# Linear attention in 256-token units with folded biases and a PSUM state; recurrence on 512 columns

**Profiler page.** How to read it: one execution, slowest core, us unless ns; L and a number is a source line. 1 busy time by engine, 2 the same in 40 slices (tenths; PEclk the granted TensorE clock), 3 DMA queues, 4 the chain that set the end, 5 groups by cost and what they waited for, 6 DMA issues and landing times. The chain is left out here.

```text
span 2029.5 us, 64530 instructions
## 1 busy us (share of the span) xinstructions
PE 1923.1 (95%) x20434; PEld 1672.5 (82%) x20434; DVE 1677.6 (83%) x5427; ACT 1465.6 (72%) x3774; POOL 1290.2 (64%) x1760
## 2 busy tenths in 40 slices
PE   4999999999999997999999999999999995699997
PEld 2888888888888886899999999999999993466664
DVE  7888888888888885799999999999999992355554
ACT  3777777777777775799999999999999981122221
POOL 3888888888888885444544444444444445577772
PEclk9999999999999999899999999999999996899998
DMA  4343434443434322122222222222222212366663
GB/s 137 106 110 106 109 108 110 106 112 104 113 103 111 94 78 73 38 62 62 59 61 61 59 62 60 59 63 59 59 63 59 59 51 63 109 199 199 187 210 110
DMA packets 228620, 190.53 MB, mean 94 GB/s; under 512 B 19264, under 2 KB 187552, under 8 KB 228448
## 3 DMA queue, kind: packets, MB, share of 16 engines
q1 hardware_dynamic: 228448, 188.22, 33.3%
HBM read 111.08 MB, written 77.07 MB: 93 GB/s over the span
## 5 line engine op out<-in xcount | busy, mean ns | idle before, releaser
L830 POOL TENSOR_SCALAR la_spread<-la_mv 112x4 f32<-112x4 f32 x231 | 54.6, 236 | 388.5 <-DVE la_mv L916 388.1
L536 POOL TENSOR_TENSOR wa_prob<-wa_prob,wa_peak 128x784 f32<-128x784 f32 x128 | 194.5, 1520 | 118.4 <-DVE wa_peak L425 118.4
L788 ACT ACTIVATE la_raised<-k_psum,la_bqk 128x224 f32<-128x224 f32 x448 | 200.6, 448 | 73.9 <-PE k_psum L682 73.9
L838 POOL TENSOR_TENSOR la_ln<-la_spread,k_exponent 112x4 f32<-112x4 f32 x231 | 239.5, 1037 | 1.8 <-ACT la_u L771 0.3
L1274 ACT ACTIVATE main_y<-k_psum,sc_cols 128x448 f32<-128x448 f32 x112 | 70.9, 633 | 209.1 <-PE k_psum L1215 209.1
L682 PE MATMUL k_psum<-la_uT,la_wt 128*128 128x224 f32 x896 | 211.2, 358 | 0.0
L771 ACT ACTIVATE la_u<-la_xc,la_ln 112x128 f32<-112x128 f32 x448 | 201.1, 515 | 13.3 <-POOL la_ln L842 13.2
L805 ACT ACTIVATE la_u<-la_tn,la_ln 112x128 f32<-112x128 f32 x448 | 201.0, 515 | 10.2 <-POOL la_ln L842 10.2
L543 POOL TENSOR_TENSOR wa_prob<-wa_prob,wa_inv 128x784 f32<-128x784 f32 x128 | 194.8, 1522 | 10.1 <-DVE wa_inv L389 10.1
L789 ACT ACTIVATE la_positive<-k_psum,la_bqk 128x224 f32<-128x224 f32 x448 | 200.8, 448 | 0.0
L417 DVE TENSOR_TENSOR wa_prob<-k_psum,wa_bias 128x784 f32<-128x784 f32 x128 | 124.9, 976 | 83.1 <-PE k_psum L272 83.1
(11 more groups left out here) (147 smaller groups left out, 5879.2 us busy)
## 6 DMA issues: line engine op xcount, KB each, us to landing
wa_xw<-in_x_tok SPq DMA_DIRECT2D x128, 224.0 KB, 2.7
wa_xT<-in_x_cm SPq DMA_DIRECT2D x128, 196.0 KB, 2.5
la_xc<-x SPq DMA_DIRECT2D x224, 112.0 KB, 2.0
t<-la_tn SPq DMA_DIRECT2D x224, 112.0 KB, 2.0
main_tb<-t SPq DMA_DIRECT2D x28, 896.0 KB, 6.0
out<-main_ob SPq DMA_DIRECT2D x28, 896.0 KB, 7.6
x<-wa_y SPq DMA_DIRECT2D x128, 112.0 KB
x<-wa_y SPq DMA_DIRECT2D x128, 56.0 KB
```

The source lines that it names most:

```text
L536: nc.gpsimd.tensor_tensor(s, s, peak[:, k % S, :].unsqueeze(2).broadcast_to([128, PAIRS * HEADS, WIN]), ALU.subtract).then_inc(lowered, 1)
L788: nc.scalar.activation(raised[:, k, j, :], src, ACT.Exp, bias=bqk[:, j:j + 1])
L838: nc.gpsimd.tensor_tensor(rstd, spread[:, :], exponent[0:CH, 0:4], ALU.pow).then_inc(rooted, 1)
```

**Starting point.**

| what | value |
|---|---|
| median time before | 2030.41 us (2029.79 to 2030.71) |
| the profiled execution: its time / its span | 2031.14 us / 2029.5 us |
| PE, DVE, ACT, POOL busy over the span | 95%, 83%, 72%, 64% |
| linear attention, 890 to 1590 us: PE / DVE / ACT / POOL busy | 700.0 / 679.6 / 644.8 / 342.0 us |
| scan, 1850 to 1900 us: PE / DVE / ACT / POOL busy | 50.0 / 28.0 / 13.7 / 39.2 us |
| first main load: wait of GpSimd for it | 20.2 us |
| blocks loaded and stored in the main scan | 28 of each, 896 KB, landing after 6.0 and 7.6 us |

**Task.**

```python
t = _to_tokens(x)
t = t + _L1_attn_ref(_ln_t(t), W, b)
t = t + _L1_ffn_ref(_ln_t(t), W, V, gamma, beta)

def _L1_attn_ref(x, W, b):
    q, k, v = split(x @ W.T + b)
    q, k = elu(q) + 1, elu(k) + 1
    kv_cum, k_cum = cumsum(k v^T over t), cumsum(k over t)
    return (q . kv_cum) / (q . k_cum + 1e-6)

def _L1_ffn_ref(x, W, V, gamma, beta):
    Wx = x @ W.T, normalised over all B*T tokens, times gamma plus beta
    y_t = sigmoid(Wx_t + y_(t-1) @ V.T)      # y_(-1) = 0
    return all y_t
```

**Change tried.** Linear attention takes all tokens as one row of 392 chunks of 128 tokens, in 196 units of two chunks; a chunk that straddles two images is treated apart (a block mask, half of the rows for the state). The biases are folded into the weights, with one added to u. The elu branch becomes one Exp over 512 columns and one VectorE instruction that reads q and k from PSUM. The state accumulates in its PSUM bank and ScalarE copies it out after every chunk. VectorE does the first normalisation, and ScalarE the evacuation of the values. The second normalisation is a scaling only; its centring moves into the FFN weights. The scan takes 32 segments of 98 steps for each image, 512 columns; its main blocks hold 7 steps and those of the warm-up 6, and GpSimd only scales. The table of scales goes to its new layout through DRAM. All loops of both stages are unrolled.

```diff
-CH = 112
-NC2 = B * NCH // 2
-COLS = B * NCH
-SB = 4
+SEGP = 128
+SEGS = 32
+STEPS = T // SEGS
+COLS = B * SEGS
 # linear attention: VectorE
+    link(nc.vector.tensor_scalar(bias[:, 0:2 * C], bias[:, 0:2 * C], 1.0, None, ALU.add))
+    link(nc.vector.tensor_tensor(fold[:, :], bias[:, :], b_u[:, 0:3 * C], ALU.subtract))
+    nc.vector.scalar_tensor_tensor(wt[:, :], fold[:, :], 1.0 / C, raw[:, :], ALU.mult, ALU.add)
+    def normalise(n):
+        nc.vector.tensor_scalar(u[:, n % S, a, :], xc[:, n % XS, a, :], mv[:, n % S, 0, a, 0:1],
+                                rstd[:, n % S, a:a + 1], ALU.subtract, ALU.mult)
-    nc.vector.scalar_tensor_tensor(fqk[:, k], raised[:, k], 1.0, positive[:, k], ALU.min, ALU.add)
+    nc.vector.scalar_tensor_tensor(fqk[:, n % S].rearrange("p j c -> p (j c)"), b_qk[:, :], 1.0, raised[:, n % S, :],
+                                   ALU.max, ALU.min)
-    nc.vector.tensor_scalar(state[:, k, 0, :], carried[:, :], on, None, ALU.mult)
-    nc.vector.scalar_tensor_tensor(state[:, k, 1, :], carried[:, :], on, b_kv[:, 0:E], ALU.mult, ALU.add)
-    nc.vector.tensor_tensor(carried[:, :], b_kv[:, E:2 * E], state[:, k, 1, :], ALU.add)
-    nc.vector.tensor_tensor(ve[:, k, :, 0:C], b_v[0:CH, 0:2 * C]..., bv[:, :]..., ALU.add)
 # linear attention: ScalarE
-    nc.scalar.activation(u[:, k, a, :], xc[:, kx, a, :], ACT.Identity, bias=..., scale=...)
-    for j in range(2):
-        nc.scalar.activation(raised[:, k, j, :], src, ACT.Exp, bias=bqk[:, j:j + 1])
-        last = nc.scalar.activation(positive[:, k, j, :], src, ACT.Relu, bias=bqk[:, j:j + 1])
+    nc.scalar.activation(raised[:, n % S, :], b_qk[:, :], ACT.Exp, bias=minus_one[:, 0:1])
+    nc.scalar.activation(ve[:, n % S, :, 0:C], b_v[:, 0:2 * C]..., ACT.Copy)
+    nc.scalar.activation(state[:, (c + 1) % S, :], b_kv[:, 0:E], ACT.Copy)
+    nc.scalar.activation(u2[:, n % S, a, 0:C], tn[:, n % XS, a, :], ACT.Copy, scale=rstd[:, row, 2 + a:3 + a])
 # linear attention: order of one TensorE step
     queries_and_keys(n)
     turn_keys(n - 1)
     turn_tokens(n + 1)
+    outer(n - 2, 0)
     numerators(n - 3)
     moments(n - 8)
-    outer(n - 2)
+    outer(n - 2, 1)
     values(n + 1)
     scores(n)
 # recurrence
+    sp.dma_start(flat.rearrange("(g c p) -> c g p", g=4, p=128), turned[:, :, :])
+    sp.dma_start(rstd[:, :, :], flat.rearrange("(g p s) -> p g s", g=NG, s=STEPS))
-    scan(nc, t2, None, CH - WARM, ..., "warm")
+    scan(nc, t2, None, STEPS - WARM, 6, ..., "warm")
-    scan(nc, t2, out, 0, ..., "main")
+    scan(nc, t2, out, 0, 7, ..., "main")
 # scan: GpSimd
     nc.gpsimd.tensor_tensor(ub, src, rstd..., ALU.mult)
-    nc.gpsimd.tensor_tensor(ub[:, k], ub[:, k], shift..., ALU.add)
```

More of the change, by code:

```diff
@@ L620, in linear_attention, with rows, begins, splits @@
         k_turned, k_out = sem("la_k_turned"), sem("la_k_out")
-        kv_ready, moved, advanced = sem("la_kv_ready"), sem("la_moved"), sem("la_advanced")
+        kv_ready, kept = sem("la_kv_ready"), sem("la_kept")
         num_ready, den_ready, den_inv, attended = sem("la_num_ready"), sem("la_den_ready"), sem("la_den_inv"), sem("la_attended")
[L623 to L631, removed]
+        scaled, counted, gram_done = sem("la_scaled"), sem("la_counted"), sem("la_gram_done")
+        def rows(dram, n):
+            return dram.rearrange("b t c -> (b t) c")[n * 2 * P:(n + 1) * 2 * P, :].rearrange("(a p) c -> p a c", p=P)
+        def begins(c):
+            return (c * P) % T == 0
+        def splits(c):
+            return (c * P) // T != (c * P + P - 1) // T
+        def ends(c):
+            return ((c + 1) * P) % T == 0
+        def outers(c):
+            return sum(not ends(i) for i in range(c))
+        steps = range(-4, UNITS + 9)
         with nc.Block() as block:
@@ L635, in _ @@
             def _(sp):
[L636 to L643, removed]
+                sp.dma_start(raw[:, :], attn_wt).then_inc(consts, 16)
@@ L644, in load @@
+                sp.dma_start(bias[:, :], bass.AP(attn_b.tensor, 0, [[0, 128], [1, 3 * C]])).then_inc(consts, 16)
+                sp.dma_start(masks[:, :, :].rearrange("p a b -> p (a b)"), masks_d).then_inc(consts, 16)
+                def load(n):
+                    if not inside(n, UNITS):
                         return
                     at_least(sp, attended, n - XS + 1)
-                    sp.dma_start(xc[:, k], chunks(x1, n)).then_inc(loaded[k], 16)
-                def store(n, k):
-                    if not inside(n, NC2):
+                    sp.dma_start(xc[:, n % XS], rows(x1, n)).then_inc(loaded[n % XS], 16)
@@ L650, in store @@
+                def store(n):
+                    if not inside(n, UNITS):
                         return
                     sp.wait_ge(attended, n + 1)
[L652 to L657, removed]
+                    sp.dma_start(rows(t2, n), tn[:, n % XS]).then_inc(stored[n % XS], 16)
@@ L658, in _ @@
+                for n in steps:
+                    load(n + 4)
+                    store(n - 4)
                 for k in range(XS):
-                    sp.wait_ge(stored[k], NC2 // XS * 16)
+                    sp.wait_ge(stored[k], len(range(k, UNITS, XS)) * 16)
             @block.tensor
             def _(pe):
-                pe.wait_ge(consts, 80)
+                pe.wait_ge(consts, 48)
                 pe.wait_ge(prep, 1)
-                nc.tensor.matmul(b_gram[:, 0:E], zero[:, 0:C], zero[:, C:C + E], start=True, stop=False, skip_group_check=True)
@@ L711, in scores, with outer @@
                     for a in range(2):
-                        c = slice(a * CH, (a + 1) * CH)
-                        mm = nc.tensor.matmul(b_at[0:CH, c], fqk[:, k, 1, c], fqk[:, k, 0, c],
-                                              start=True, stop=True)
+                        c = slice(a * P, (a + 1) * P)
+                        mm = nc.tensor.matmul(b_at[:, c], fqk[:, n % S, 1, c], fqk[:, n % S, 0, c], start=True, stop=True)
                     mm.then_inc(a_ready, 1)
-                def outer(n, k):
-                    if not inside(n, NC2):
+                def outer(n, a):
+                    c = 2 * n + a
+                    if not inside(n, UNITS) or ends(c):
@@ L720, in outer @@
                         return
[L721 to L729, removed]
+                    if a == 0:
+                        pe.wait_ge(k_out, n + 1)
+                        pe.wait_ge(v_out, n + 1)
@@ L730, in numerators @@
+                    at_least(pe, kept, outers(c))
+                    part = slice(64, P) if splits(c) else slice(0, P)
+                    fresh = begins(c) or splits(c)
+                    nc.tensor.matmul(b_kv[:, 0:E], kt[part, n % S, a, :], ve[part, n % S, a, :], start=fresh, stop=True,
+                                     skip_group_check=True).then_inc(kv_ready, 1)
+                def numerators(n):
+                    if not inside(n, UNITS):
                         return
                     pe.wait_ge(a_out, n + 1)
-                    pe.wait_ge(advanced, n + 1)
+                    pe.wait_ge(v_out, n + 1)
@@ new lines, in numerators @@
+                        mm = nc.tensor.matmul(b_num[:, a * E:(a + 1) * E], aT[:, n % S, a, :], ve[:, n % S, a, :],
+                                              start=True, stop=begins(c), skip_group_check=True)
+                        if not begins(c):
+                            p = 64 if splits(c) else P
+                            mm = nc.tensor.matmul(b_num[0:p, a * E:(a + 1) * E], fqk[:, n % S, 0, a * P:a * P + p], state[:, c % S, :],
+                                                  start=False, stop=True, skip_group_check=True)
@@ L747, in moments @@
                     mm.then_inc(counted, 1)
[L749 to L755, removed]
-                    values(n + 1, (k + 1) % S)
-                    scores(n, k % S)
-                pipeline(pe, step, **run)
+                pe.wait_ge(folded, 1)
@@ L760, in _ @@
+                for n in steps:
+                    queries_and_keys(n)
+                    turn_keys(n - 1)
+                    turn_tokens(n + 1)
+                    outer(n - 2, 0)
+                    numerators(n - 3)
+                    moments(n - 8)
+                    outer(n - 2, 1)
+                    values(n + 1)
+                    scores(n)
             @block.scalar
             def _(act):
-                act.wait_ge(consts, 80)
-                def normalise(n, kx):
-                    if not inside(n, NC2):
-                        return
-                    k = kx % S
-                    act.wait_ge(shifted, n + 1)
-                    act.wait_ge(loaded[kx], (n // XS + 1) * 16)
-                    for a in range(2):
-                        last = nc.scalar.activation(u[:, k, a, :], xc[:, kx, a, :], ACT.Identity, bias=ln[:, k, 1, 0, a:a + 1],
-                                                    scale=ln[:, k, 0, 0, a:a + 1])
-                    last.then_inc(normed, 1)
```

(145 more changed lines are left out.)

435 lines of the change are left out of this document (186 added, 249 removed).

**Effect.** The kernel now needs 2.5% less time.

The changed kernel takes 1978.8 us (median of four runs, 1977.04 to 1979.41) against 2030.1 us for the kernel before on the same chip: a ratio of 0.9747, 95% interval 0.973 to 0.9764.

The account below looks back on a forecast made before the run. The prediction took TensorE to bound both changed stages, linear attention and the scan. From 2030 us it took 67 for columns, added 8 for the scores' wait and 5 for the recurrence: 1976 us, range 1950 to 2003.

Parts of the forecast that it names:

- attention, columns: Linear attention: 224 units of 3.79 us (849 us) become 196 of about 3.99 us (782 us), 67 us less.
- attention, scores' wait: Linear attention: scores wait for the combined features; 0.04 us allowed for each unit, 8 us more.
- recurrence: The scan: steps save 6 us, but larger blocks, set-up and warm-up cost more; net 5 us more.
- first step: Linear attention and scan: TensorE bounds both, so relief of VectorE and ScalarE alone buys almost nothing.
- The size of the unit: Linear attention: projections, scores and turning of tokens grow by 128/112, together 0.19 us, giving about 3.99 us a unit.
- just in time: Linear attention: the combination, about 0.70 us, starts 0.3 us after the moments and ends as the scores start, 1.12 us.
- First load and last store: Scan's edges: blocks of 7 steps double both, costing perhaps 4 us each.
- Set-up and warm-up: Before the main scan: the longer set-up adds 2 us and the warm-up 2 us.
- The steps themselves: Scan: 112 steps of 2.34 us (262 us) become 98 of about 2.61 us (256 us), 6 us less.
- GpSimd's lost pass: Scan: GpSimd makes one pass fewer, which returns 1 us.
- The strongest way to slower: Linear attention: second outer product waits for ScalarE's state copy, features miss scores; 4.45 us units, near 2058 us; slower 0.05.

**Why the prediction came out right, with two terms mis-sized.**

The main cause is TensorE's streamed columns: in linear attention TensorE sets the pace in both kernels, and most of its matmuls cost the same for 112 tokens as for 128, because they stream 128 or 129 channels either way. In a unit of two chunks only the projections (0.77 to 0.87 us), the scores (0.39 to 0.45 us) and the turning of the tokens (0.20 to 0.22 us) grew with the tokens; the other 2.4 us stayed. So 196 full units cost less than 224 smaller ones. Without waits the 128-token unit takes 3.996 us, and the old unit took 3.801 us: 223 x 3.801 - 195 x 3.996 = 68.4 us saved. The change as made takes 4.120 us a unit and so gives 195 x 0.124 = 24 us back. In the table, start is the time up to the first feature combination, drain the time from the last one to the copy of the moments (L962 before, L978 after), and the recurrence is all behind it:

| part | predicted | measured |
|---|---|---|
| attention, columns | -67 | -68.4 |
| attention, scores' wait | +8 | +24.2 |
| attention's start and drain | not counted | +1.6 and -3.6 |
| recurrence | +5 | -6.2 |
| sum | -54 | -52.4 (spans: -52.5) |

- The prediction's first step was that TensorE bounds both stages and that the other engines' relief buys almost nothing. As to throughput in linear attention this was right. With the two moment matmuls of each unit made twice the old kernel took 97 us more; with ScalarE's two Relu passes left out of each unit it took 4.1 us less. For VectorE it rests on the first of these runs, as no run relieved VectorE alone. The step was incomplete as to delay: with two Relu passes a unit loaded back onto ScalarE in the changed kernel the time rose by 64.6 us, since the copy of the state then came too late for the second outer product.
- The size of the unit, 3.99 us for 128-token chunks, was right: 3.996 us measured once the wait is taken away.
- The term that failed most is the allowance of 0.04 us a unit for the scores, with the combination ending "just in time". It is 0.124 us. The prediction had the right chain (numerators, denominators, combination, scores) and the right length of the combination, 0.70 us against 0.69 measured. Two things were short. It let the combination start 0.3 us after the moments, where its own rows of the old kernel have 0.39 us (1201.64 to 1202.03) and the changed kernel also has 0.39. And it counted to the combination's end, though the weight load of the scores has to wait as well: it starts 0.05 us after the combination ends, and 0.11 us ahead of its matmul when nothing holds it. With both, the scores are ready to start 0.39 + 0.69 + 0.05 + 0.11 = 1.24 us after the moments, where TensorE needs 1.11 us to reach them: 0.13 us late. Moving the combination ahead of the denominators removes the wait and gives 1955.4 us.
- The recurrence was forecast 5 us slower and is 6.2 us faster, a miss in direction. The step that failed is the price of everything around the steps. First load and last store of the larger blocks, "perhaps 4 us each", cost 0.7 us (at 317 instead of 216 GB/s) and 2.1 us. Set-up and warm-up, 2 us each in the prediction, cost 0.3 us each: 11.4 to 11.7 us from the copy of the moments to the first load of the warm-up, and 42.1 to 42.4 us from there to the first main load. The steps themselves save 8.3 us (98 x 2.59 = 254 us against 112 x 2.34 = 262 us), where 6 us were forecast, and GpSimd's lost pass gives back 1.2 us, as forecast. Together: -8.3 + 2.8 + 0.6 - 1.2 = -6.1 us.
- The strongest way to slower, a unit of 4.45 us through the hand-over of the state, didn't happen: the copy of the first state ends at 1202.90 us, 0.20 us before the weight load of the second outer product and 0.31 us before its matmul. With the Relu passes put back that wait did come, with a unit of 4.445 us and 2043.4 us, though there the scores didn't wait.

The two errors, 16 us too little for the scores' wait and 11 us too much for the recurrence, mostly cancelled. That the total came within 3 us of 1976 us is luck in so far; the direction and the greater part of the size, the 68 us of columns, are not.

The Trainium skill, "Perfetto Trace Analysis", section "Identifying the Most-Contended Engine", warns that the busy share of the matmuls is no good measure of how near TensorE is to its limit. The traces agree: TensorE reads 609 of 610 us busy in the changed kernel and 610 of 610 with the combination moved ahead, though 0.124 us of each 4.12 us unit, 3%, was a wait. The busy time of the weight loads rose as the wait went, but by 1% only, from 576.6 to 583.4 us.

**What to carry to other kernels.**

Count TensorE's work by streamed columns, and see which of them shrink with the tile: those that don't are saved by making tiles full. When engines run in program order, the order of two instructions on an engine with slack can cost the engine without any; an instruction whose result TensorE needs soon shouldn't stand behind one that waits for TensorE (24 us here). And relief of an engine that doesn't set the pace bought almost nothing here (4 us), but the slack may be what a new hand-over lives on (65 us).

**What the runs showed of the hardware.**

A wait of TensorE for a weight load that another engine releases can hide in the timeline. The scores of the changed kernel show no idle time in most units, though in 151 of the 167 that could be read between 900 and 1600 us they waited; what gives it away is that weight load and first matmul start at the same time (both at 1203.89) instead of 0.11 us apart, and that the group lasts 0.71 instead of 0.61 us. With the combination moved ahead of the denominators the weight load led by 0.10 or 0.11 us in all of 175 units.

Doubling the block of a load, from 896 to 1792 KB, cost 2.0 us at the median (6.0 to 8.0 us); a store of a block grew from 7.6 to 11.9 us at the median while loads ran beside it, and the wait for the last one, with nothing beside it, by 2.1 us.
